# Order of the first loads and of the loads at the end of stage 0 in an eight-core attention and feed-forward kernel

## What was changed

At the start the load of x tile 0 is issued before the five constants, and tiles 1 and 2 after them. GpSimd waits until tile 0 has landed before it issues wkv; the first two of the four wq loads, so far issued at once, wait until tiles 4 and 9 (counted from 0) have been normalized. At the end of stage 0 the first two gate and the first two up slabs of stage 1 are issued before the stores of result tiles 6 and 7, as soon as their slots have been summed, in place of after the last store.

```diff
         def sync_prog(sync):
-            sync.dma_start(out=sid[:], in_=IDN).then_inc(ld_const, 16)
-            sync.dma_start(out=sid32[:], in_=IDN32).then_inc(ld_const, 16)
-            sync.dma_start(out=sh128[:], in_=H128).then_inc(ld_const, 16)
-            sync.dma_start(out=sh64[:], in_=H64x2).then_inc(ld_const, 16)
-            sync.dma_start(out=gT[:], in_=g_normT).then_inc(ld_const, 16)
...
-            for i in range(3):
-                ldx(i)
+            ldx(0)
+            sync.dma_start(out=sid[:], in_=IDN).then_inc(ld_const, 16)
+            sync.dma_start(out=sid32[:], in_=IDN32).then_inc(ld_const, 16)
+            sync.dma_start(out=sh128[:], in_=H128).then_inc(ld_const, 16)
+            sync.dma_start(out=sh64[:], in_=H64x2).then_inc(ld_const, 16)
+            sync.dma_start(out=gT[:], in_=g_normT).then_inc(ld_const, 16)
+            ldx(1)
+            ldx(2)
             for k in range(3):
                 ldslab(k)
...
                 for k in slabs_d(t):
                     if k + 3 < NSL:
                         ldslab(k + 3)
+                if t == 6:
+                    for oc in range(2):
+                        for mi, w in enumerate((WgT, WuT)):
+                            wait_slab_used(sync, NSL - 4 + 2 * mi + oc)
+                            sync.dma_start(out=wraw[:, 2 * mi + oc, :], in_=w[oc]).then_inc(ld_ring[2 * mi + oc], 16)
                 sync.wait_ge(n_rdy, t + 1)
                 sync.dma_start(out=s_scr[t], in_=sT[:, t % 2, :]).then_inc(st_s[t % 2], 16)
-
-            for oc in range(2):
-                for mi, w in enumerate((WgT, WuT)):
-                    wait_slab_used(sync, NSL - 4 + 2 * mi + oc)
-                    sync.dma_start(out=wraw[:, 2 * mi + oc, :], in_=w[oc]).then_inc(ld_ring[2 * mi + oc], 16)
             end_stage(sync)
...
         def gpsimd_prog(gpsimd):
+            gpsimd.wait_ge(ld_x[0], 16)
             gpsimd.dma_start(out=wkv[:], in_=WkvG).then_inc(ld_wkv, 16)
             for g in range(4):
-                if g >= 2:
+                if g < 2:
+                    gpsimd.wait_ge(xab_rdy, 5 + 5 * g)
+                else:
                     gpsimd.wait_ge(q_mm, 8 * (g - 1))
                 gpsimd.dma_start(out=wq[:, g % 2, :, :], in_=WqG[g]).then_inc(ld_wq[g % 2], 16)
```

## The computation

```python
def reference(x, g_norm, Wq, Wkv, Wout, g_out, w_gate, w_up, w_down):   # x: (4, 2048, 2048) f32
    xn = layernorm(x)
    # attention, 16 heads of 128, one shared k and v
    a = layernorm(xn) * g_norm
    q = l2norm(a @ Wq * 16) * 4
    k, v = split(a @ Wkv);  k = l2norm(k) * 4
    s = layernorm(concat_heads(softmax(q @ k.T) @ v) @ Wout) * g_out
    # feed-forward: activations quantized per token, weights ternary
    # weight_quant(w): scale = 1/mean(|w|);  clip(round(w*scale), -1, 1) / scale
    xq = act_quant(xn)
    t = silu(xq @ weight_quant(w_gate).T) * (xq @ weight_quant(w_up).T)   # 8192 wide
    f = act_quant(fwht(t)) @ weight_quant(w_down).T
    return x + s * silu(f)
```

## Baseline

| what | us |
|---|---|
| time, median of 3 runs (lowest to highest) | 2702.43 (2696.02 to 2719.65) |
| the profiled execution's own time | 2699.53 |
| its span, slowest core (core 5) | 2698.0 |
| spans of the eight cores | 2656.5 to 2698.0 |
| PE busy | 2145.6 (80%) |
| DVE busy | 1376.9 (51%) |
| ACT busy | 1367.4 (51%) |

### One profiled run, no edit

How to read it: one execution, slowest core, us unless ns; L and a number is a source line. 1 busy time by engine, 2 the same in 40 slices (tenths; PEclk the granted TensorE clock), 3 DMA queues, 4 the chain that set the end, 5 groups by cost and what they waited for, 6 DMA issues and landing times.

```text
span 2698.0 us, 34998 instructions; the slowest of 8 cores (2656.5 to 2698.0 us)
## 1 busy us (share of the span) xinstructions
PE 2145.6 (80%) x12452; PEld 1088.2 (40%) x12452; DVE 1376.9 (51%) x1369; ACT 1367.4 (51%) x1365; POOL 58.0 (2%) x109
## 2 busy tenths in 40 slices
PE   1446775799997898897978888888883599999995
PEld 0334333565643343343433333333331455555542
DVE  2764222665633555554647777777772433333320
ACT  2655445788935666566655555555551322222210
POOL 0000000000000000000000000000000000100010
PEclk9666997899999998999989999999996799999998
DMA  7566659867747999999997998999977623333211
GB/s 174 187 207 215 169 159 182 271 228 241 236 151 245 295 299 288 289 275 288 288 274 232 270 286 270 283 271 281 274 247 218 232 82 107 110 110 110 79 58 45
DMA packets 154906, 574.99 MB, mean 213 GB/s; under 512 B 12016, under 2 KB 77680, under 8 KB 100208
## 3 DMA queue, kind: packets, MB, share of 16 engines
q1 hardware_dynamic: 145760, 529.74, 64.2%
q0 software_dynamic: 8976, 43.00, 7.3%
HBM read 523.41 MB, written 67.11 MB: 219 GB/s over the span
## 4 chain that ended last, share of the span: by engine, by line
PE 40%; DMA 18%; DVE 17%; ACT 11%; issue 9%; SPq 3%; another core or an unknown queue 1%; DVEq 1%; ACTq 0%; POOL 0%; POOLq 0%
PE pd L429 16%; DMA wdraw<-WdT 6%; DMA wraw<-WuT 5%; DVE wd8s L874 5%; DVE wt L831 5%; PE qp L429 4%; PE pwo L429 4%; PE psS L429 4%; PE pav L429 3%; ACT wsg L1049 3%; DMA z1r<-z_scr 3%; ACT wdsg L1090 2%; SPq L341 2%; DMA wraw<-WgT 2%; PE kvp L429 2%
## 5 line engine op out<-in xcount | busy, mean ns | idle before, releaser
L429 PE MATMUL pu<-iaT,wt 128*128 128x512 bf16 x2048 | 479.4, 395 | 0.0
L429 PE MATMUL pg<-iaT,wt 128*128 128x512 bf16 x2048 | 454.0, 380 | 26.8 <-DVE wt L831 24.0
L429 PE MATMUL pd<-wd,y2T 128*128 128x512 fp8e4 x2048 | 456.4, 380 | 13.4 <-ACT sil L1105 13.1
L831 DVE SCALAR_TENSOR_TENSOR wt<-wraw,thrB,wsg 128x2048 fp8e4<-128x2048 f32 x128 | 296.7, 2349 | 78.5 <-ACT wsg L1049 77.6
L429 PEld LDWEIGHTS pu<-iaT,wt 128*128 128x128 fp8e4 x2048 | 208.4, 102 | 265.6 <-issue 43.3
L429 PEld LDWEIGHTS pg<-iaT,wt 128*128 128x128 fp8e4 x2048 | 200.3, 98 | 270.7 <-issue 32.2
L429 PEld LDWEIGHTS pd<-wd,y2T 128*128 128x128 bf16 x2048 | 198.2, 98 | 246.6 <-issue 21.9
L1021 ACT ACTIVATE attnU<-psS,ksc 128x1024 bf16<-128x1024 f32 x256 | 261.7, 1112 | 59.4 <-PE psS L429 58.7
L1049 ACT ACTIVATE wsg<-wraw,thrB 128x2048 bf16<-128x2048 f32 x128 | 250.9, 1994 | 42.8 <-DMA wraw<-WgT 23.4
L1109 ACT COPY y2T<-pt 128x1024 bf16<-128x1024 bf16 x64 | 64.7, 1011 | 313.5 <-PE pt L614 313.5
L907 DVE TENSOR_REDUCE zmx<-z 128x1 f32<-128x1024 f32 x64 | 78.1, 1220 | 273.1 <-ACT z L1117 273.1
(11 more groups left out here) (128 smaller groups left out, 2113.2 us busy)
## 6 DMA issues: line engine op xcount, KB each, us to landing
wraw<-WgT SPq DMA_DIRECT2D x128, 1024.0 KB, 13.7
wraw<-WuT SPq DMA_DIRECT2D x128, 1024.0 KB, 12.4
wdraw<-WdT SPq DMA_DIRECT2D x128, 1024.0 KB, 11.3
z_scr<-z1st SPq DMA_DIRECT2D x64, 512.0 KB, 12.1
z1r<-z_scr SPq DMA_DIRECT2D x64, 512.0 KB, 3.8
wd_scr<-wd8s SPq DMA_DIRECT2D x64, 256.0 KB, 4.9
wd<-wd_scr SPq DMA_DIRECT2D x8, 2048.0 KB, 26.1
wq<-WqG POOLq DMA_DIRECT2D x4, 2048.0 KB, 22.8
```

The costliest lines, as they stand in the source:

```text
L429: return tensor.matmul(out, w, x, start=start, stop=stop, skip_group_check=skip)
L831: vector.scalar_tensor_tensor(wt[:, oc % 2, mi, :, :], wraw[:, sl, :], thrB[:, mi:mi + 1], wsg[:, mi, :], ALU.is_gt, ALU.min, saturate=Fal ...
```

## A guess before measuring

The prediction took waits for transfers to bound the kernel at its start and at the border, with VectorE pacing the tile loop. 2702 less 24 (start) less 8 (border) gave 2670 us, range 2655 to 2690.

## Measured

New time over old: 0.9879, so faster.

| | before | after |
|---|---|---|
| time, median, us | 2712.36 (10 runs, beside those of after) | 2669.36 (9 runs) |
| ratio after / before, 95% interval | | 0.9879 (0.9842 to 0.9916) |
| span of the profiled execution, slowest core | 2698.0 | 2667.8 |
| spans of the eight cores | 2656.5 to 2698.0 | 2631.3 to 2667.8 |

The kernel became 1.2% faster, about 33 us. The forecast was 2670 us with a range of 2655 to 2690.

What follows compares the result with a forecast made beforehand.

Steps and rivals of the forecast that it cites:

- What made the small loads slow: Kernel start: small transfers and x crawl between wq packets; with the change x lands near 8 us, constants near 12.
- The new first wait: Kernel start: TensorE waits for wkv, issued near 9 us and landing in 17, so it starts near 26, 25 us earlier.
- That the tile loop keeps the gain, less 1 us: Tile loop: runs at VectorE's pace and keeps the start gain; wq loads among x loads of tiles 5 to 15 lose 1 us.
- The border, 8 us: Between stages 0 and 1: slabs issued from about 855 to 860 land before stage 1, first sign some 8 us earlier.
- the opening of stage 1 is held by transfers, so this should last: Opening of stage 1: transfers hold it, so the earlier first sign should last in the time, counted as 8 us.

## Afterwards

### Why the time came out as predicted, and which steps missed

**Main cause.** The measured 1.2% (ratio 0.9879) comes for the most part from the start of the kernel. With the start part alone the ratio was 0.9897 (0.9858 to 0.9936), and with the border part alone (the early slab loads between stages 0 and 1) 1.0013 (0.9978 to 1.0048). On the median core (the median of the eight spans of a run, averaged over the runs) the start part alone took 25.3 +- 2.3 us off. Before, x tile 0 and the constants travelled together with three casting loads of GpSimd, wkv and two of wq. gT, 8 KB, took 37.8 us to land, x tile 0 took 40.13 us, and TensorE first worked at about 50 us. After, gT took 4.9 us and x 5.47, and TensorE started at 23.6.

**What made the small loads slow: right for the constants, not for x.** The prediction blamed the wq loads, which nothing needs before the q projection at 249 us, and said that the small transfers and x crawl between their packets. Holding back wq and nothing else moved TensorE's start from 49.6 to 24.9 us. The DMA issues of the kernel before show steps (KB, us to landing):

```profile
sh<-H SPq DMA_DIRECT2D x1, 32.0 KB, 13.8
sh<-H64x SPq DMA_DIRECT2D x1, 32.0 KB, 26.2
gT<-g_normT SPq DMA_DIRECT2D x1, 8.0 KB, 37.8
```

The last three constants landed about 12 us after each other, though they were issued within 1 us. With wkv and no wq load beside them they took 9.5 to 10.4 us, and 4.1 to 4.9 where wkv too was held until x had landed. The packets recorded in the trace of the kernel before (core 5) show what a step is made of. gT went as 128 packets of 64 bytes, which started one by one between 25.8 and 40.2 us; in the same stretch 113 packets of wq started, 16 KB each, of 1.52 us (median). That is eight packets of gT for each of the 16 engines if they are spread evenly, and eight turns of 1.52 us are 12.2 us. The Trainium skill, DMA: Bandwidth & Descriptors, section Queues, rings and completion order, says that each DMA engine serves the queues that have work in turn, one whole packet at a time. The nearly equal numbers of packets, 128 against 113, and the steps of 12 us agree with it.

x tile 0 did not crawl between those packets. It stood behind the constants in the in-order queue of SyncE: the first 8 KB packet of that queue started at 36.4 us, and the tile was there 7 us later, at 43.5. That is why putting x ahead of the constants helps too, without taking the wq packets away.

**The new first wait: right.** It was said that TensorE would wait for wkv, about 17 us of landing, and start near 26. wkv took 16.14 us, and the start was 23.6 on the median core, 26.0 earlier than before.

**Hold and order: either is enough.** The prediction took the two edits at the start as one and gave neither a share. Each alone brings nearly the whole gain: with only wq held back the q projection began at 231.4 us, with only the new order (x first, then the constants, wkv after x) at 231.2, with both at 229.7 (249.0 before). The median core was at 2658.6 and 2661.5 us, in one run each, against 2658.8 with both and 2684.1 before. What differs is where the wq loads then collide with x: under the new order alone an x load issued at 37.12 us took 23.24 us, with the hold a later one is hit.

**That the tile loop keeps the gain, less 1 us: wrong, the term was 8 us.** The prediction counted 1 us for the wq loads that now fall among the x loads, because these are issued at least a tile ahead. Of the 26.0 us, 25.0 are still there where the tiles of the other half begin, and 18.2 at the q projection. The own tiles take some 16 us each, those of the other half 10; the second wq load was issued at 157 us, among the short ones, and one x load there took 26.47 us (core 3). VectorE waited 3.0 to 9.9 us for such a load, on every core. With that wq load issued three tiles earlier no x load on any core took more than 16.5 us, the wait was gone on all cores and the q projection began at 224.4, 6.4 us earlier. The late load was indeed issued more than a tile ahead, 18 us before VectorE was ready for it; what failed is that a landing beside a wq load takes longer than that. Why the first wq load, issued among the long tiles, cost no wait was not tested. In the time of the whole kernel the 6.4 us were not found: ratio 0.9898 with the load moved, 0.9879 without. The Trainium skill, DMA: Bandwidth & Descriptors, section Issuing engines are not separate DMA queues, says that loads of GpSimd and SyncE run on the same 16 engines and interleave; the 26.47 us, against a median of 8.3 for the x loads of that core, agree.

**The border, 8 us: right at the border, not shown in the time.** From the last matmul of stage 0 to the first sign of stage 1 (ScalarE's work on the first gate slab) it took 11.5 us in place of 18.9, so 7.4 us were won there. The step "the opening of stage 1 is held by transfers, so this should last" is what failed for the border part alone: the median core ended at 2683.9 +- 1.5 us against 2684.1 +- 1.7. Of the 128 slabs of stage 1, the lead was 7.3 us at the 9th and 0.4 us at the 33rd, in one execution of each kernel. With most of the first w_down loads taken out, so that the DMA engines were busy 0.57 of the time in place of 0.97, the same edit moved the median core from 2639.3 to 2632.0, and stage 1 took 1097 to 1100 us on every core. The loss was seen only with the full w_down loads, with which stage 1 took 1126 to 1176 us, different from core to core and from execution to execution. How they take it back was not shown. It also stays open what the border part is worth on top of the new start. Three sets of runs with both had the median core at 2650.9 +- 2.0, 2651.6 +- 3.0 and (second wq load moved) 2653.3 +- 3.9, the three with the new start or one half of it alone at 2658.8 +- 1.6 and, in one run each, 2658.6 and 2661.5. That speaks for some 7 us, but these were not all run side by side, and the time ratios (0.9879, 0.9862 and 0.9898 against 0.9897) do not separate.

**The sum.** The forecast was 24 us at the start plus 8 at the border, 32, or 2670. In the trace 18.2 us stand at the q projection and 25.9 at the first sign; in time it is about 33 us, with an interval from 23 to 43 (0.9842 and 0.9916 of 2702). The start was to give 25 us and gave 26.0 at the first transpose, of which 18.2 were left at the q projection, so that term was 7 us too favourable; the 8 us of the border cannot be confirmed in the time. About 7 of the 33 us lie behind the first sign and have no cause in the runs. That 2669 came out so near to 2670 is luck; the interval is wide enough to hide all of this.

### What to carry to other kernels

Look at which large load shares the DMA engines with the first small ones: an 8 KB constant that takes 37.8 us is a sign that a load nobody needs yet is in the way, and either holding that load back or putting the needed one ahead may cure it; here each did, and the two together brought little more. When a held load is put in later, look in the trace whether the loads beside it still land in time: here an x load issued 18 us ahead took 26.47 us to land, and moving the wq load from the tiles of 10 us to those of 16 removed the wait. A head start given to a stage whose DMA engines are 97% busy has to be measured at the end of that stage, not at its beginning.

### What the runs showed of the hardware that was not expected

A load of 8 KB that goes as 128 packets of 64 bytes, beside a load with packets of 16 KB and 1.52 us on another queue, took 37.8 us from issue to landing, about 12 of them for its own packets; its size hardly mattered, as the 32 KB loads before it took the same steps of 12 us.

Stage 1 with the DMA engines 97% busy at 291 GB/s on a core varied by 27 us between the cores of one execution; at a share of 0.57 and 192 GB/s it varied by 1 us (1097 to 1098) for the same instructions. With the full loads, the spread of the cores was itself larger than the border effect that was to be measured.
